# Row-tiled score matmuls and zeroing moved to GpSimd in a grouped self-attention stage

**Trace summary.** How to read it: one execution, slowest core, us unless ns; L and a number is a source line. 1 busy time by engine, 2 the same in 40 slices (tenths; PEclk the granted TensorE clock), 3 DMA queues, 4 the chain that set the end, 5 groups by cost and what they waited for, 6 DMA issues and landing times. The chain is left out here.

```text
span 1154.9 us, 15769 instructions
## 1 busy us (share of the span) xinstructions
PE 992.3 (86%) x5060; PEld 748.4 (65%) x5060; DVE 765.6 (66%) x1644; ACT 720.6 (62%) x1598; POOL 343.5 (30%) x433
## 2 busy tenths in 40 slices
PE   5899999566897677898828999999999996399997
PEld 3566665465785553454426888888888885278886
DVE  6799998764466254665195777777777765646665
ACT  4999999243565535556345766776677664256664
POOL 5300000410675010000262232223222323067774
PEclk9655555666998878999867999999999997699999
DMA  9000000000540221110000000000000000054442
GB/s 348 22 1 1 1 1 1 1 1 8 165 128 1 78 95 52 31 26 2 1 1 1 1 1 1 2 1 1 1 1 1 1 1 1 9 171 131 127 130 64
DMA packets 33200, 46.44 MB, mean 40 GB/s; under 512 B 10027, under 2 KB 17247, under 8 KB 32735
## 3 DMA queue, kind: packets, MB, share of 16 engines
q1 hardware_dynamic: 33119, 45.44, 12.9%
HBM read 40.53 MB, written 4.72 MB: 39 GB/s over the span
## 5 line engine op out<-in xcount | busy, mean ns | idle before, releaser
L471 ACT ACTIVATE banks<-banks,a_minus_max 128x512 f32<-128x512 f32 x256 | 171.3, 1280 | 4.3 <-DVE a_minus_max L359 4.3
L1675 POOL TENSOR_SCALAR e_probs<-e_probs,e_inverse 128x589 f32<-128x589 f32 x128 | 97.8, 764 | 244.2 <-DVE e_inverse L1840 244.2
L359 DVE TENSOR_REDUCE a_minus_max<-banks 128x2 f32<-128x1024 f32 x128 | 156.2, 1224 | 18.9 <-PE banks L383 8.2
L471 ACT ACTIVATION_READ_ACCUMULATOR banks<-banks,a_minus_max 128x1 f32 x256 | 152.2, 826 | 0.0
L1783 ACT ACTIVATE e_probs<-e_probs,e_minus_max 128x589 f32<-128x589 f32 x128 | 101.4, 792 | 38.5 <-DVE e_probs L1849 38.5
L1849 DVE TENSOR_SCALAR_CACHE_REDUCE e_probs<-banks,l1b_row_shift 128x589 f32<-128x589 f32 x128 | 105.7, 826 | 10.4 <-PE banks L1683 10.1
L1210 DVE TENSOR_REDUCE d_x_padded<-banks 128x4 f32<-128x1024 f32 x64 | 76.7, 1222 | 51.2 <-PE banks L1315 50.6
L1859 DVE TENSOR_TENSOR e_turned_low<-banks,e_turned_high 128x512 fp32r<-128x512 f32 x128 | 87.9, 687 | 31.4 <-ACT e_turned_high L1793 31.4
L1793 ACT CAST e_turned_high<-banks 128x512 fp32r<-128x512 f32 x128 | 74.8, 585 | 48.8 <-PE banks L1715 48.7
L383 PE MATMUL banks<-a_k_high,a_head_high 32*128 32x512 f32 x256 | 98.2, 768 | 5.0 <-ACT banks L471 2.7
L846 POOL TENSOR_TENSOR f_gated<-f_gated,f_route_wide 128x512 f32<-128x512 f32 x64 | 82.7, 1293 | 60.9 <-ACT f_gated L920 32.6
(11 more groups left out here) (359 smaller groups left out, 2456.1 us busy)
## 6 DMA issues: line engine op xcount, KB each, us to landing
f_route_wide<-route_scratch SPq DMA_DIRECT2D x128, 128.0 KB, 3.0
c_route_wide<-route_scratch SPq DMA_DIRECT2D x64, 128.0 KB, 3.2
k_w_f<-in_w SPq DMA_DIRECT2D x1, 3280.0 KB, 20.8
d_q_stack<-split_scratch SPq DMA_DIRECT2D x96, 32.0 KB
k_w_de<-in_w SPq DMA_DIRECT2D x1, 2048.0 KB, 13.5
split_scratch<-d_e SPq DMA_DIRECT2D x8, 256.0 KB, 2.4
l_w_abc<-in_w SPq DMA_DIRECT2D x1, 1736.0 KB, 8.0
d_k_stack<-split_scratch SPq DMA_DIRECT2D x96, 16.0 KB
```

Of the source, the lines that this page charges most:

```text
L359: dve.tensor_reduce(minus_max[:, i, :], k.ps[:, 2 * slot:2 * slot + 2, :], AX_X, ALU.max, negate=True).then_inc(sem["max_ready"], 1)
L471: last = act.activation(k.ps[:, 2 * slot + side, :], k.ps[:, 2 * slot + side, :], ACT.Exp, bias=minus_max[:, i, side:side + 1], accum_out= ...
L1675: pool.tensor_scalar(at, at, inverse[:, s % 4:s % 4 + 1], 1.0, ALU.mult, ALU.mult).then_inc(sem["normed"], 1)
```

**Old kernel.**

| what | us |
|---|---|
| time, median of 3 runs (1149.92 to 1156.94) | 1155.26 |
| time of the profiled execution | 1156.94 |
| its span | 1154.9 |
| `attn1`: first instruction to first `scores` matmul | 365.5 to 406.5 |
| first `scores` to first `turned_scores` | 406.5 to 433.8 |
| last `scores` starts | 540.9 |
| last `turned_scores` starts | 562.4 |

**Reference program.**

```python
q = x @ q_w.T + q_b
xd = conv1d(x, conv_w, stride=2, padding=1, groups=C) + conv_b   # 512 -> 256 positions
k = xd @ k_w.T + k_b
v = xd @ v_w.T + v_b
# heads: q (4, 16, 512, 8), k and v (4, 16, 256, 8)
att = softmax(einsum('bhnd,bhmd->bhnm', q, k) * scale, axis=-1)
out = einsum('bhnm,bhmd->bhnd', att, v) @ out_w.T + out_b
```

**Change tried.** Three things are changed. A `scores` step becomes four matmuls of 24 rows and 256 columns, one for each query tile and head, each on the partitions of its own head; the two heads go to two banks, and the view that the maximum reads is turned to match. The zeroing of `q_stack`, `k_stack` and `v_wide` moves from ScalarE to memsets of GpSimd, after its norm work and ahead of its wait for `v_zeroed`, and ScalarE's order of the norms becomes one batch earlier. The ones go into all four halves of `k_stack` by four DMAs, issued after the second load; `turned_scores` waits for them.

```diff
@@ sync @@
-                    sp.wait_ge(sem["ones_set"], 1)
-                    for j in range(4):
-                        row_at = 32 * j + MAX_ROW
-                        sp.dma_start(stack_words[1][row_at:row_at + 1, hf, j, :, :].rearrange("p g t -> p (g t)"),
-                                     ones_row[j:j + 1, :]).then_inc(loaded[b][i], 16)
...
             load(1)
+            sp.wait_ge(sem["k_zeroed"], K_RING)
+            sp.wait_ge(sem["ones_set"], 1)
+            for j in range(4):
+                row_at = 32 * j + MAX_ROW
+                sp.dma_start(stack_words[1][row_at:row_at + 1, :, j, :, :].rearrange("p r g t -> p r (g t)"),
+                             ones_row[j:j + 1, :].unsqueeze(1).broadcast_to([1, K_RING, 2 * NK])
+                             ).then_inc(sem["ones_loaded"], 16)
@@ gpsimd @@
             pool.memset(ones_row[:, :], 1.0).then_inc(sem["ones_set"], 1)
+            pool.memset(stack_words[0][:, 0, :, :], 0.0).then_inc(sem["q_zeroed"], 1)
+            for i in range(K_RING):
+                pool.memset(stack_words[1][:, i, :, :, :], 0.0).then_inc(sem["k_zeroed"], 1)
+            pool.memset(v_wide[:, :, :, :, :], 0.0).then_inc(sem["v_zeroed"], 1)
+            for b in range(1, B):
+                pool.memset(stack_words[0][:, b, :, :], 0.0).then_inc(sem["q_zeroed"], 1)
             pool.wait_ge(sem["v_zeroed"], 1)
@@ vector, maximum @@
-                out = minus_max[:, hf, 2 * (x % 2):2 * (x % 2) + 2, at:at + 3:2]
-                src = k.ps[:, s_bank(use):s_bank(use) + 2, :].rearrange("p q (s t) -> p q s t", t=NK)
+                out = minus_max[:, hf, 2 * (x % 2):2 * (x % 2) + 2, at:at + 3:2].rearrange("p q s -> p s q")
+                src = k.ps[:, s_bank(use):s_bank(use) + 2, :].rearrange("p s (q t) -> p s q t", t=NK)
@@ tensor, scores @@
-                    pe.wait_ge(loaded[b][g // 2], LOADED + (64 if x // 8 < K_RING else 0))
+                    pe.wait_ge(loaded[b][g // 2], LOADED)
...
-                    last = pe.matmul(k.ps[:, s_bank(use) + i, :].rearrange("p (s t) -> p s t", t=NK),
-                                     q_stack[:, b, g, q * P:(q + 1) * P],
-                                     k_stack[:, x // 8 % K_RING, first:first + 2, g % 2, :], start=True, stop=True)
+                    for s in range(2):
+                        rows = slice(32 * (first + s), 32 * (first + s) + HD * TERMS)
+                        last = pe.matmul(k.ps[:, s_bank(use) + s, i * NK:(i + 1) * NK],
+                                         q_stack[rows, b, g, q * P:(q + 1) * P],
+                                         k_stack[rows, x // 8 % K_RING, first + s, g % 2, :], start=True, stop=True)
@@ tensor, turned_scores @@
+                if w == 0:
+                    pe.wait_ge(sem["ones_loaded"], 64)
@@ scalar @@
-            zero_keys(0)
             scalar_norm(0)
             take_x(0)
-            zero_queries(0)
+            scalar_norm(1)
             high(0)
-            scalar_norm(1)
             take_x(1)
-            zero(v_wide[:, :, :, :, :].rearrange("p b t h c -> p (b t h c)"), "v_zeroed")
+            scalar_norm(2)
             high(1)
-            scalar_norm(2)
             take_x(2)
-            zero_keys(1)
+            scalar_norm(3)
             high(2)
-            scalar_norm(3)
             take_x(3)
-            zero_queries(1)
             high(3)
-            for i in range(2, B):
-                zero_keys(i)
-                zero_queries(i)
             take_fold()
```

More of the change, by code:

```diff
@@ L1025, in attn1 @@
         names = ["in_psum", "xT_ready", "conv_ready", "q_done", "kv_done", "q_high", "k_high", "q_low", "k_low",
-                 "v_taken", "pad_set", "scaled", "taps_ready", "v_zeroed", "v_ones", "ones_set", "pairs_ready",
+                 "v_taken", "pad_set", "scaled", "taps_ready", "v_zeroed", "v_ones", "ones_set", "ones_loaded", "pairs_ready",
                  "folded", "fold_taken", "score_high", "biases_high", "s_filled", "s_taken", "t_filled", "t_taken",
```

**Forecast.** The prediction took the stage's steady steps to be bound by TensorE. Its terms, -9 (scores), -2 (ones) and +2.5 (zeroing), summed to about -8.5 us, giving 1147 us with a range of 1136 to 1163 us.

**Outcome.** Slower: a run takes 1.4% more time than it did.

The changed kernel took 1173.79 us (median of 4 runs, 1164.96 to 1176.83) against 1153.26 us of the kernel before in the same comparison: ratio 1.0136, with a 95% interval of 1.0087 to 1.0186. The ratio leaves out runs that lie over 1.5% above the fastest of their kernel; the medians in this text are of all runs. The change makes the kernel slower. Over 21 executions in all the changed kernel took 1157.27 to 1185.76 us, with a median of 1173.72.

A forecast was written before the change was run, and what follows sets the result against it.

The forecast's parts named there:

- The 9 us of TensorE's time: Steady part: a `scores` step falls from two 512-column passes to two of 256, 0.22 us less in about 40 of 64 steps.
- The 2.5 us of the zeroing: Stage start: memsets up to `v_wide` end at 389.6 us, TensorE waits 5.5 us more, earlier norms give back about 3.
- The 2 us of the ones: Ahead of the second half's maxima: SyncE loses the ones from its second loads, 2.4 us, so about 2 us off.
- The other side, the clock: Steady part of 107 us: few-row matmuls lower the clock, stretching it a fifth or more, about 1175 us; slower over 1%: 0.20.

**Why the prediction was wrong.**

The forecast was 1147 us, 8.5 us faster; the kernel became 20.5 us slower by the medians. Two causes carry that.

GpSimd's memsets held up VectorE's norm at the start of the stage. With the zeroing alone moved to GpSimd, the kernel took 1162.74 us against 1154.48 us, 8.3 us more, and the time to the first scores was 47.3 us where it had been 41.1. With the same zeroing held back until the norms were done, the changed kernel took 1157.36 us in place of 1173.79 to 1179.45, and that time was 35.3 us.

The second and larger cause is TensorE's granted clock, which falls where the scores are matmuls of 24 rows. The kernel with the zeroing alone and the changed kernel start alike (47.3 and 47.4 us); then the steady part, from the first to the last turned scores, is 129.1 us at a clock of 0.94 in the one, and 141.9 and 142.3 us at 0.79 and 0.78 in two traces of the other. The time went from 1162.74 to 1173.79 us, though the new ones, the other thing that the two differ in, save some. The rows are what matters: the same four matmuls put into the kernel before over all 128 rows left the mean clock of its ten runs at 0.843 to 0.856 and the time at 1152.15 us, and over 24 rows the clocks were 0.814 to 0.850 and the time 1164.66 us. With the zeroing held back, nine of the ten runs of the changed kernel had a mean clock of 0.829 to 0.841, below each of the 29 runs of the kernel before (0.842 to 0.857). What it is in matmuls of few rows that keeps the clock low was not found.

- **The 9 us of TensorE's time (0.22 us for each of 40 steps, since a `scores` step would be two passes of 256 columns in place of 512).** This step failed. The pace of the row-tiled matmuls was read rightly from the first layer, where all matmuls have 32 rows and pairs of them overlap: here a second pair of 24-row matmuls added 0.12 us to the first. But here they stand between matmuls of 128 rows. In two steps at full clock the scores saved 0.17 us, and the next weight load, which no longer runs ahead, cost 0.19: two steps went from 3.14 to 3.18 us, and a half, waits included, from 15.80 to 15.6 us. Over eight halves that is under 2 us, not 9. By the Trainium skill, page TensorE: Matmul & The Clock Gate, section The mechanism, a weight load overlaps matmuls in flight only where its row group differs. The same section of the Trainium skill has it pulled ahead of them also where it goes to the background weight buffer. For the 24-row loads the trace agrees with the first, with 27.7 us of idle time ahead of them (37 waits, part of them at the lower clock) against 5.7 (7 waits). For full rows the first does not hold, since before the change loads started 0.24 us ahead of their matmuls on the same rows; no trace shows which buffer a load goes to, and the measurement decides.
- **The 2.5 us of the zeroing (memsets that end 5.5 us later than ScalarE did, less 3 us from the earlier norms).** The wait was the wrong one. The memsets up to `v_wide` were forecast to end at 389.6 us and TensorE to wait for them; they ended at 385.17 (12.2 us for 14,336 elements of a partition, where 14.6 was reckoned from a small one). What cost was VectorE, which the prediction did not look at: 18.59 us for two instructions that take 0.6, TensorE idle for 16 us behind them, and 6.3 us at the start of the stage. ScalarE's earlier norms gave back more than was reckoned, 5.8 us net once the memsets were out of the way. The Trainium skill, page SBUF — State Buffer, section Who interferes with whom, says that VectorE's `tensor_scalar` in a 2-port mode and GpSimd shut each other out for a whole instruction, whichever is issued first. The trace agrees on the kind of instruction (four adds that read PSUM ran beside a memset in their usual 0.62 us); in which mode the `tensor_scalar` ran, it does not show. It differs on two points: VectorE was held not for one memset of 1.79 us but until nine long ones and most of four short ones behind them were over, and its first `tensor_scalar` is recorded 0.2 us ahead of the first long memset (372.74 against 372.94 us) and lost all the same.
- **The 2 us of the ones.** Right in kind and a little small: the first interval between two sets of maxima went from 21.56 to 18.26 us. In three other kernels with the old ones it was 20.9 to 21.7 us, with the new scores alone 21.27; in two others with the new ones 18.21 and 19.62. The ones were not run alone, and what this shorter interval is worth in the kernel's time is not shown.
- **The other side, the clock.** The prediction named it, priced it at 1175 us by a steady part of 107 us a fifth or more longer, and gave slower only 0.20, without a reason; its sum put the clock at nothing. This failed too: the clock made the steady part some 13 us longer. The kernel came to 1173.79 us, but that this is so near the price is luck: the part of 107 us (first turned scores to last scores) became 120.2 us, an eighth longer, and 6.3 us of the loss are the start's, which was not in the price. The evidence was in hand: the first layer, always busy with 32-row matmuls, ran at 0.50. Here the scores' 0.43 of the 1.59 us of a step were enough to bring stretches of 30 us and more at 0.50.

How the 20.5 us divide is less certain. By the ratios the zeroing costs 0.85%, the whole change 1.36% (2.15% when the changed kernel was run again), and the 24-row scores as the only change nothing (1.0022), though that ratio rests on six of ten runs and the four others took 1173.90 to 1185.93 us; by the medians of all runs the zeroing and the scores add to 18.5 us. What is left between them may be where the clock's low stretches fell. The changed kernel has two long ones in each of its traces (27 and 34 us), the 24-row scores alone and the kernel with the zeroing held back one of 30 and 31 us each in theirs; whether the idle TensorE of the start helps to bring the second was not found. With full rows it cost no clock (0.94).

**What to carry to other kernels.**

Here row tiling halved the columns that the scores stream and gained under 2 us at full clock, because each change between full-row and 24-row matmuls cost time at the weight load, while the clock dropped under a TensorE that never rested. So count the changes of tiling in a step before the columns saved, and read the granted clock of a stage that is already tiled so. Moving memsets to an idle GpSimd was not free while VectorE had a `tensor_scalar` from SBUF to SBUF to do; held back behind those, the same memsets did not hold up the start, which became 5.8 us shorter. Look at every engine that shares something with the one that takes the work over, not only at the one that gives it away.

**What the runs showed of the hardware that was not expected.**

A `tensor_scalar` of VectorE waited 18 us through nine long memsets of GpSimd in a row, without getting in between two of them. After a pause of 1.65 us TensorE was busy for 34 us on end at its lower level of 1.2 GHz, with a mix of 128-row and 24-row matmuls, and came back without any change in the work; with full rows in the scores the clock was back within 11 us throughout this stage in all three traces, after a pause of 7.42 us too. The kernel with the 24-row matmuls as its only change spread over 35 us in ten runs; the same with full rows over 8, and the kernel before over 15 in 29 runs.
